# Queries evacuated on ScalarE, and one multiply folded into the FP4 scaling

## The diff under test

The queries are taken out of PSUM by ScalarE with `activation(Identity, bias, scale)`, which computes scale times input plus bias, where VectorE added the bias and then multiplied by the scale. So the query biases are multiplied by `logit_scale` once, in the preparation. On ScalarE the evacuation stands near the end of the slot, ahead of that of the keys. In `scaled` the factor `1 - 2^-24` is no instruction of its own any more: it is the scalar of a `scalar_tensor_tensor` that forms rows times factor times inverse scale.

```diff
         link(dve.tensor_scalar(logit_scale[:], logit_scale[:], FD ** -0.5, None, MUL))
+        link(dve.tensor_scalar(cols[:, 0, :], cols[:, 0, :], logit_scale[:], None, MUL))
...
             link(dve.reciprocal(inv_scale[:, 0:k], scale[:, 0:k]))
-            link(dve.tensor_scalar(inv_scale[:, 0:k], inv_scale[:, 0:k], 1.0 - 2.0 ** -24, None, MUL))
-            link(dve.tensor_tensor(qn[:, 0:k * BLK].rearrange("p (a k e) -> p a k e", a=a, e=BLK), blocks,
-                                   spread(inv_scale), MUL))
+            link(dve.scalar_tensor_tensor(out=qn[:, 0:k * BLK].rearrange("p (a k e) -> p a k e", a=a, e=BLK), in0=blocks,
+                                          scalar=1.0 - 2.0 ** -24, in1=spread(inv_scale), op0=MUL, op1=MUL))
...
-        def take_q(b):
-            dve.wait_ge(wide_full, USE["Q", b] + 1)
-            for c in range(QC):
-                ins = dve.tensor_scalar(q_sb[:, b % 2, c, :], wide[:, c * T:(c + 1) * T], cols[:, 0, c:c + 1],
-                                        logit_scale[:], ADD, MUL)
-            ins.then_inc(wide_free, 1)
...
-        take_q(0)                               # VectorE, before its slots
...
-            if ahead("Q", t) is not None:       # VectorE, last in the slot
-                take_q(ahead("Q", t))
...
+        def take_q(b):
+
+            act.wait_ge(wide_full, USE["Q", b] + 1)
+            for c in range(QC):
+                ins = act.activation(q_sb[:, b % 2, c, :], wide[:, c * T:(c + 1) * T], ACT.Identity,
+                                     bias=cols[:, 0, c:c + 1], scale=logit_scale[:])
+            ins.then_inc(wide_free, 1)
...
         take_q_rows(0)
+        take_q(0)
...
+            if ahead("Q", t) is not None:       # ScalarE, before the keys
+                take_q(ahead("Q", t))
             if ahead("K", t) is not None:
                 take_k(ahead("K", t))
```

## The computation

```python
x = x + xattn(layernorm(x), ctx, ...)          # 16 heads of 64, the long part
x = x + attn(layernorm(x), ...)                # below
x = x + ffn(layernorm(x), ...)                 # below

# attn
x = x + pos_encoding
Q, K, V = x @ Wq.T + bq, x @ Wk.T + bk, x @ Wv.T + bv      # 16 heads of 16
logits = (Q @ K.T) / sqrt(16) * (1 + 0.1*red + 0.05*blue + 0.15*yellow)
out = softmax(logits) @ V * out_factor
x = norm(x + out @ Wo.T + bo)

# ffn
def fp4_quant_dequant(x):                      # blocks of 16
    scale = maximum(max(abs(xb)) / 6.0, 1e-12)
    xn = xb / scale
    return GRID[searchsorted(MID, abs(xn))] * sign(xn) * scale
h = silu(q(x) @ q(w_gate).T) * (q(x) @ q(w_up).T)
return q(h) @ q(w_down).T
```

## Where the time went without the edit

| | |
|---|---|
| median of 3 runs | 2627.98 us |
| profiled execution, its own time | 2626.43 us |
| span of the profile | 2624.6 us |
| busy PE, PEld, DVE, ACT | 97%, 69%, 79%, 80% |
| last part, attention and FFN | from about 2328 us to the end |
| 2320 to 2400 us | granted PE clock 0.74 |
| 2440 to 2520 us | granted PE clock 0.91 |

### Profiler output for the unedited kernel

One profiled execution on the slowest core, in us unless ns is written; L12 is line 12 of the kernel. 1 busy time (PEld: TensorE's weight loads), 2 busy tenths in 40 slices (PEclk: granted clock), 3 DMA queues, 4 the chain that ended last, 5 costly groups with the idle time before them and its releaser, 6 DMA issues. The chain is left out here.

```text
span 2624.6 us, 69635 instructions
## 1 busy us (share of the span) xinstructions
PE 2537.4 (97%) x26068; PEld 1815.9 (69%) x26068; DVE 2064.9 (79%) x7772; ACT 2111.5 (80%) x3201; POOL 130.0 (5%) x276
## 2 busy tenths in 40 slices
PE   6999999999999999999999999999999999988887
PEld 3777777777777777777777676777777776765564
DVE  5877777888778777777888777877777788758777
ACT  4888888888888888888888888888888888855772
POOL 0000000000000000000000000000000000020000
PEclk9999999999999999999999999999999999987998
DMA  2000000010000000020000000110000000110000
GB/s 94 8 10 9 9 9 4 7 55 25 9 9 9 9 9 9 9 73 8 3 9 7 9 9 8 41 40 9 9 9 9 4 7 7 38 39 1 2 7 10
DMA packets 43860, 42.25 MB, mean 16 GB/s; under 512 B 24032, under 2 KB 38528, under 8 KB 43648
## 3 DMA queue, kind: packets, MB, share of 16 engines
q1 hardware_dynamic: 43648, 40.18, 4.9%
HBM read 39.12 MB, written 1.05 MB: 15 GB/s over the span
## 5 line engine op out<-in xcount | busy, mean ns | idle before, releaser
L472 DVE MAX8 cand<-scores 128x8 f32<-128x128 f32 x4096 | 825.1, 276 | 268.8 <-issue 266.2
L516 DVE SCALAR_TENSOR_TENSOR probs<-scores,top,probs 128x1024 f32<-128x1024 f32 x512 | 647.3, 1292 | 149.2 <-POOLq L350 147.0
L621 ACT ACTIVATE probs<-scores,neg_max 128x1024 f32<-128x1024 f32 x512 | 590.0, 1163 | 1.8 <-DVE neg_max L492 1.8
L760 PE MATMUL ring<-keys,q_x 64*128 64x512 f32 x2048 | 510.0, 617 | 5.6 <-issue 5.6
L593 ACT ACTIVATE scores<-ring 128x1024 f32<-128x1024 f32 x512 | 503.9, 1025 | 13.5 <-PE ring L760 5.3
L783 PE MATMUL o_acc<-pt,values 128*64 128x128 f32 x8192 | 504.8, 276 | 0.0
L593 ACT ACTIVATE pt<-ring 128x1024 f32<-128x1024 f32 x512 | 499.0, 1039 | 3.5 <-PE ring L775 3.5
L729 PE MATMUL ring<-wv_x,ctx_sb 128*128 128x128 f32 x4096 | 492.8, 279 | 0.1
L729 PEld LDWEIGHTS ring<-wv_x,ctx_sb 128*128 128x128 f32 x4096 | 468.5, 192 | 27.6 <-issue 26.5
L721 PE MATMUL ring<-ctx_sb,wk_x 128*128 128x512 f32 x1024 | 467.8, 600 | 0.0
L783 PEld LDWEIGHTS o_acc<-pt,values 128*64 128x64 f32 x8192 | 443.3, 137 | 17.3
(11 more groups left out here) (193 smaller groups left out, 1528.1 us busy)
## 6 DMA issues: line engine op xcount, KB each, us to landing
ctx_sb<-ctx_t SPq DMA_DIRECT2D x16, 1024.0 KB, 5.2
wq_x<-w_pack SPq DMA_DIRECT2D x32, 128.0 KB, 2.3
wk_x<-w_pack SPq DMA_DIRECT2D x32, 128.0 KB, 2.2
wv_x<-w_pack SPq DMA_DIRECT2D x32, 128.0 KB, 2.1
wo_x<-w_out SPq DMA_DIRECT2D x32, 128.0 KB, 2.0
x_sb<-x SPq DMA_DIRECT2D x1, 1024.0 KB, 5.6
out<-x_out SPq DMA_DIRECT2D x8, 128.0 KB, 1.7
gate_in<-w_gate SPq DMA_DIRECT2D x1, 768.0 KB, 4.4
```

The costliest lines, as they stand in the source:

```text
L472: last = dve.max(cand[:, h, head, 8 * k:8 * k + 8], scores[:, h, head, k * GRP:(k + 1) * GRP])
L516: dve.scalar_tensor_tensor(out=probs[:, head, chunk], in0=scores[:, par, head, chunk], scalar=top[:, par, head, TOPK - 1:TOPK], in1=probs[ ...
L621: act.activation(probs[:, head, chunk], scores[:, par, head, chunk], ACT.Exp, bias=neg_max[:, par, head:head + 1], scale=float(D) ** -0.5, ...
L760: ins = pe.matmul(dst, q_sb[rows, h, :], keys[rows, c * CH:(c + 1) * CH], start=True, stop=not with_mask)
```

## A guess before measuring

VectorE was taken to bound the weight stage, and later a chain of waits from TensorE to VectorE and ScalarE in every slot. Terms of about 6 us, less 1 us for the clock, gave 2623 us, range 2619 to 2628.

## Timing with the edit

Change in run time: -0.27%.

| | before | after |
|---|---|---|
| median of 9 runs each | 2624.2 us (2621.99 to 2628.27) | 2617.87 us (2614.37 to 2620.3) |
| ratio, 95% interval | | 0.9973 (0.9962 to 0.9983) |
| profiled execution, its own time | 2626.43 us | 2620.3 us |
| span of the profile | 2624.6 us | 2618.5 us |

The kernel is faster by 0.27%, which is 7.1 us of 2624.2 (4.5 to 10.0 by the interval). The median of before, 2627.98 us from 3 runs, became 2624.2 us with six runs more.

The account below looks back on a forecast made before the run.

Parts of the forecast that it names:

- starting level: The time of the kernel before from which the forecast gain was subtracted: 2627.98 us, the median of 3 runs.
- 1 us taken off for the clock: After the weight stage TensorE is the next limit and earlier work meets the low clock: 1 us less gain.
- The weight stage: VectorE, the limit there, loses six scalings (1.3 us) and one evacuation of queries (1.9 us): 3.2 us gained.
- The first evacuation: Query evacuation between two TensorE products on either engine: about 1.9 us become 1.6 on ScalarE, 0.3 us gained.
- The later evacuations: Queries of the two later batches, right before the maximum of the logits: mostly fit ScalarE's idle time, 0.5 and 0.2 us gained.
- The later quantisations: About nine of the sixteen later quantisations lie on the chain, each 0.21 us shorter: 1.9 us gained.
- The way to a slower kernel: Moved evacuations delay ScalarE up to 1.6 us in three slots, TensorE's clock stays low: about 2634 us; chance of slower 0.07.

## Review

### Why the prediction was partly right

Forecast were 2623 us, 5 us below the median then known, from a sum of 6 us less 1 us for the clock. Measured were 2617.87 us, which is 7.1 us below the kernel before by the ratio (4.5 to 10.0) and outside the forecast range of 2619 to 2628 us. The direction was right, and so was the main mechanism. Two steps failed: the starting level, which was 3.8 us too high, and the 1 us taken off for the clock, which had the wrong sign, as the granted clock rose with the change. A slot below is one unit of attention, the piece of work in which VectorE takes one maximum of the logits.

**The main cause of the gain** is the shorter row of dependent VectorE instructions: with the factor folded and nothing else changed the kernel took 0.16% less (0.06% to 0.26%), 4.2 us. Moving the queries alone gave 0.04% (-0.05% to 0.14%), nothing that can be measured. Together they gave more than the sum, 0.27% and 0.32% in two sets of runs.

The excess goes with TensorE's clock. Among runs of one chip with the same mean granted clock, 0.982, the kernel before averages 2623.3 us (9 runs), folding alone 2619.1 (3), moving alone 2622.2 (3) and both 2617.9 (2): 4.2 and 1.1 us for the parts and 5.4 us for both. The rest of the 8.4 us measured there came with more clock, a mean of 0.9834 against 0.9804. The traces show where: from the last maximum of the logits to the last addition, where no queries are taken out any more, the kernel with the factor folded alone took 65.9 us in its trace and the full change 62.3 and 62.4 in its two, with the same instructions. The largest piece of that is the last product of the kernel: 5.6 to 5.8 us, mostly at the low clock, in both traces of the kernel before and in both single parts, 3.0 us in both traces of the full change, 2.7 us that nothing hides.

**The starting level.** The forecast was hung on the median of 3 runs, 2627.98 us. With 9 runs it was 2624.2 us, 3.8 us lower, about as much as half of the whole effect. The single runs of this kernel lie between 2617.7 and 2629.6 us in four sets of runs. A range in absolute time had to hold that as well; it was made for the change alone. The 7.1 us taken from the assumed level would have given 2620.9 us, inside the range, so this step alone put the result outside it.

**The weight stage, 3.2 us forecast.** Six folded steps and one evacuation of queries (their copy out of PSUM) were counted. The steps were sized right: 0.22 us each in the trace. There are more of them than six: with the factor folded alone the maximum of slot 8 comes 1.74 us earlier, eight steps. The evacuation that leaves VectorE was 1.9 us in the sum, and with the queries moved alone the maximum of slot 6 came 1.8 us earlier; with the factor folded alone it came 1.3 us earlier. So each part alone gave what was forecast. In the full change the same maximum came 1.5 us earlier in one trace and 2.6 in the other, in place of 3.1: in the first of them TensorE made the next queries in 5.80 us where it had taken 4.51, the clock being lower, and VectorE then waited 1.33 us for the projection of the values, which TensorE makes behind the logits. What leaves the fullest engine of a stage is gained only up to its next wait.

**The first evacuation, 0.3 us forecast, 0 measured.** Its four activations were priced by those of the keys, 1.6 us. They took 1.93 us, as long as VectorE's 1.90. An activation with bias and scale read from memory takes 574 ns where one with the bias alone takes 486, mean of 16 each. The Trainium skill, "ScalarE: Activation LUTs", section "What ACT_TABLE_LOAD costs", says that each `[128,1]` pointer operand adds about 93 ns; the trace agrees with 88 ns.

**The later evacuations, 0.5 and 0.2 us forecast.** They came out near that, with a wide spread. From the maximum of slot 10 to that of slot 12 the two traces of the full change gained 0.5 and 0.8 us, of which 0.22 is a folded step that lies there too (with the factor folded alone the same stretch is 0.22 us shorter); with the queries moved alone it was 0.9 us. ScalarE, idle 1.37 us in the kernel before, took the work. For the last batch, slot 18 to slot 20, the full change gained 0.5 and 0.2 us, again with 0.22 for a folded step, and the moved queries alone 0.0: there the maximum came over 1 us earlier and VectorE then waited for TensorE.

**The later quantisations, nine steps of 0.21 us, 1.9 us forecast.** The trace keeps the size of a step, 0.21 to 0.23 us, and from the last maximum to the end six of them are carried. How many count in all can't be read off, because between them the clock moves the two traces apart by more: two traces of the changed kernel differ by 2.7 us at the maximum of slot 27, counted from slot 0.

**The 1 us taken off for the clock had the wrong sign.** It was argued that work which comes earlier meets the low clock. The mean granted clock of the full change was higher, 0.9823 and 0.9834 in two sets of runs, against 0.9804 of the kernel before beside the second set. The low stretches moved. In one trace of the full change the one at the end fell on the last product but one, which hides behind VectorE, and in the other both products were fast. That the clock falls there because TensorE waits is shown by idle products that were added in TensorE's waits of the last 60 us: they raised it from 0.84 to 0.97 over the end of the kernel before, and took the last product from 5.75 to 3.02 us. This agrees with the Trainium skill, "TensorE: Matmul & The Clock Gate", section "What's actually happening", by which the gate goes by how busy the array has been. The added products did not make that kernel faster (ratio 1.0, 0.9992 to 1.0009).

**The way to a slower kernel** that was named, moved evacuations that delay ScalarE while TensorE keeps its low clock, did not come: counted from slot 0, the exponentials behind the moved evacuations started earlier than before in all three slots (23.07, 80.20 and 127.34 us, against 24.30, 82.65 and 131.74).

**What stays open.** With the queries moved and only half of the quantisations folded the kernel was no faster than before, 1.0002 with the weights folded and 0.9994 with the others, both within 0.001. By the count of steps they should have been 3 and 2.7 us faster. Part of it goes with the clock, whose mean was 0.9805 and 0.9803 there, 0.002 to 0.003 below that of the full change and a little below the 0.9810 of the kernel before beside them. Over all runs a mean clock higher by 0.001 went with about 1.1 us less. An estimate for equal clock, worked out from that, puts the two kernels 0.7 and 2.5 us (each by 0.9 either way) ahead of the kernel before: the second is then what the count gives, the first is not. The one trace of each is of one of its shortest executions and does not settle it: behind the last maximum the first took 65.4 us and the second 62.4, as little as the full change, and yet its usual run is no faster. What makes the low stretches fall well with all parts together, and badly with some of them, was not found.

### What to carry to other kernels

Fold a constant factor into the product that follows it when the instructions are short and depend on each other: the saving is the whole short instruction and its handover, 0.22 us here, each time it lies on the chain. Before work is moved off the fullest engine, look for that engine's next wait in the trace, since the gain ends there; and price an activation by one with the same operands. Where TensorE has waits and its clock goes up and down, look at the mean clock of every run: the single parts of this change did not add up in time (4.2 and 1.1 us against 8.4), and at equal clock they did (against 5.4), as far as a few runs show. Three runs gave a starting level that was 3.8 us off; 12 runs beside 30 of the kernel before gave an interval of 0.1% either way.

### What the runs showed of the hardware that was not expected

The same twelve products of 256 columns took 3.02 us at the end of one kernel and 5.75 us at the end of another that differs in 25 short VectorE instructions and 16 evacuations. The same low clock costs 2.7 us on the last product, and hardly anything on the last but one (4.66 in place of 3.02 us), where it only fills TensorE's wait for VectorE. Two kernels whose instructions behind the last maximum are the same took 65.9 and 62.3 us for them. Runs of one kernel on one chip spread over 11 us (2618.14 to 2629.49 us in 30 runs), and their mean clocks from 0.978 to 0.985: the three fastest, 2618.14, 2618.38 and 2619.97 us, had 0.985, 0.982 and 0.985, and those at 0.979 took 2624.43 to 2629.49 us. The mean clock goes with the time but does not fix it: at 0.981 three runs took 2628.4 to 2628.9 us.
